# A causal attention block with 16 small heads: the order of its work and its PSUM banks written anew, one value projection moved behind a selection

## The edit

Four things change. `TURNS` is a new string; in it 86 events are "D" where there were 91. The constants of `Course` are new, so that banks and the places of the operand DMAs come out anew. In the prologue the value projection of chunk 3, `("V", 3)`, stands behind the two selections of chunk 2, `("E", 2, 0)` and `("E", 2, 1)`, instead of ahead of them. And a path is added by which ACT copies score banks to SBUF and POOL takes their maxima; its table `OUT_OF` is empty, so it emits no instruction.

```diff
+OUT_OF = {}
+COPIED_OUT = [(n, unit) for n in OUT_OF for unit in ...]
+POOL_MAXIMA = 1.7
...
-            ... (37.0, 1.1, "V", 2), (40.0, 1.1, "V", 3),
-            (44.0, 0.9, "E", 2, 0), (45.0, 0.9, "E", 2, 1), (45.0, 0, "H", 3, 0), ...
+            ... (37.0, 1.1, "V", 2),
+            (44.0, 0.9, "E", 2, 0), (45.0, 0.9, "E", 2, 1), (47.0, 1.1, "V", 3), (45.0, 0, "H", 3, 0), ...
...
-    LOAD, COLUMN, GAP, ENTRY, EXIT = 0.096, 1 / 2400, 0.007, 0.122, 0.082
-    TO_ACT, TO_DVE, TO_PE, ACT_TO_PE = 0.302, 0.181, 0.149, 0.18
-    DVE_FIX, ACT_FIX, M_WORK, O_WORK, PLACED, VFIX = 0.064, 0.05, 0.51, 0.49, 1.25, 0.079
+    LOAD, COLUMN, GAP, ENTRY, EXIT = 0.102, 1 / 2400, 0.020, 0.112, 0.079
+    TO_ACT, TO_DVE, TO_PE, ACT_TO_PE = 0.296, 0.175, 0.140, 0.155
+    DVE_FIX, ACT_FIX, M_WORK, O_WORK, PLACED, VFIX = 0.110, 0.070, 0.55, 0.55, 1.25, 0.100
+    COPIES = {"E": 1.2, "V": 0.5, "X": 0.5}
...
-            self.arrived += (self.loads + LANDED,)
+            self.arrived += (self.loads + LANDED + (g >= 2),)
...
+            if kind in self.COPIES and e[0] > 0:
+                self.act = max(self.act, self.pe) + self.COPIES[kind]
+            if kind == "H" and e[0] > 1:
+                self.act = max(self.act, ready) + 0.55
+            if event == ("T", NC - 1, 1):
+                self.pool = max(self.pool, 52.4)
...
-    "ppppppppppppppAppppppApppAAppApAApMpppAAppApAppApppAAppApAApAppMppppApASASDASSSASSASVSAASDVASVSAVSASDASSASAASSSVADASAASA"
...
-    "SSSSAVadVVccSSSSSSMVbdVVcdSSSSSSecVVddSSfcSSVVOedaeVSgcSSfdSSVbeceSSSVdeVSSgdSSVOeeVVVafObfagdffebgcfefcgdgegffgfgefggg"
+    "pppppppppppppppApppAAppppAApppApApMppppAApAAppAApppAAppApppAApppppppADASASSMSASASVASSVSASADVSSASVSASSASSSAVASSASSASSSSA"
...
+    "cSAOdcSSSAAAVVVSSSSSSMVecadfcVVSSSSSSVObdVaeVddVSScdSSSSgcSedbeVVSSSSfdSOVVcedeSSSSgdafeeVVbffecfVVOagdfgebgcgefdgffegfg"
+    "gfgg"
```

More of the change, by code:

```diff
@@ L72, in products @@
     return [(t, unit[1], c, (t + 1) * TOK) for t in tiles], (0, last * TOK) if len(tiles) == 2 else (last * TOK, None)
+OUT_OF = {}
+COPIED_OUT = [(n, unit) for n in OUT_OF for unit in units(n)[OUT_OF[n][0]:-len(OWN[TASKS[n][2:]]):OUT_OF[n][1]]]
+POOL_MAXIMA = 1.7
 def mask_widths(masked):
@@ L194, in __init__ @@
         self.over_s, self.loads, self.arrived = (None,) * NG, 0.0, ()
-        self.scaling = 0.0
+        self.scaling, self.outs, self.pooled = 0.0, (at, at), 0.0
         self.placed, self.scaled = (0.0,) * NC, (0.0,) * len(TASKS)
@@ L314, in take @@
                     end = self.product(hl, w, ready)
-            self.reduced(end, maxima_time(n, unit))
+            if (n, unit) in COPIED_OUT:
+                self.act = max(self.act, end + self.TO_ACT, self.outs[0]) + 0.09 + 2 * CH / 1200
+                self.give(self.act + self.ACT_TO_PE, self.took)
+                self.pool = max(self.pool, self.act + 0.25) + POOL_MAXIMA
+                self.outs, self.pooled = (self.outs[1], self.pool + 0.1), self.pool + 0.2
+            else:
+                self.reduced(end, maxima_time(n, unit))
             if unit == units(n)[-1]:
-                self.dve += 0.22
+                self.dve = max(self.dve, self.pooled) + 0.22
                 self.due += ((self.dve + self.TO_PE, "M", n),)
@@ L454 @@
 TURNS = (
-    "ppppppppppppppAppppppApppAAppApAApMpppAAppApAppApppAAppApAApAppMppppApASASDASSSASSASVSAASDVASVSAVSASDASSASAASSSVADASAASA"
[L456 to L462, removed]
-    "SSSSAVadVVccSSSSSSMVbdVVcdSSSSSSecVVddSSfcSSVVOedaeVSgcSSfdSSVbeceSSSVdeVSSgdSSVOeeVVVafObfagdffebgcfefcgdgegffgfgefggg"
+    "pppppppppppppppApppAAppppAApppApApMppppAApAAppAApppAAppApppAApppppppADASASSMSASASVASSVSASADVSASSASVSASSASSSAVASSASSASSSA"
+    "AASVSAAVSDAVMAVSASOSAAVSSASSVASSSVAASSVSSAASSSASVADSOSASSAVASAASDVSAASDVASSSAVSAADVADMVSSAASSVASASVSSASSDAVVASASSASSSVSA"
+    "SASSSAVASDAVSASASSVAASSSVSADAVADASAASSSVSASSOVMASASSVASSASSASSSVSASVSSASSAVASSVASASSVSASSSOSAASSVSSASASSAADVASSSVSASASVA"
+    "DVMDADVMAASSVSASSVASADVSSSAASVDASSSAASSVASDAVDAVDASVSSASSAVAASSSVDAVVASSODADOSASADVADAVDAVMDDLVDAASSSVSSSAVSSADVKSSADAVA"
+    "SSDAVSSASSMVADASVASDAVDASASDAVSSASAVSASSVASSSAVMASSVASDAVDADOSASASSVAADSVSSASASVSAASSSVASDAVSSVASSASVSSSADVMASVSADVASSSA"
+    "SODASSVASSAVDSAVASDAVASSSVSASSSVASSSAVVDAASSDAVSASSVASDAVASASSVSADASSSASASOASSVAASDVMSSADVASSAVSSASVASASSVDSAVSSASVDAASV"
+    "SASVASDAVSSASSSOOSADASASSVASADVSASDAVAASSSVASSSAVDAAVDSAVSASSSMVAASSSVDASSSASASVASADVSSSAVSASSAVSSASVASDAVSSSASSVASDSVSA"
+    "DSVSSAASSVASDAVSSASSVMDSSAVSSSSAVSSADVDADVDSSSAVASDSSVMDAVVOSSADVOSSDAVacDSSAVDASSbcDDVSSDVADVDDSSSVMVSASSSVSSSDAVVVDSSc"
+    "cSAOdcSSSAAAVVVSSSSSSMVecadfcVVSSSSSSVObdVaeVddVSSScdSSSSgcSedbeVVSSSfdSOVVcedeSSSSgdafeeVVbffecfVVOagdfgebgcgefdgffegfg"
+    "gfgg"
 )
@@ L472 @@
     last.update((b, e) for b in HELD.get(e, ()))
+OUT = {e[1:]: i for i, e in enumerate(e for e in SCHEDULE if e[0] == "A" and e[1:] in COPIED_OUT)}
 STEP = {e[1:3]: i for i, e in enumerate(e for e in SCHEDULE if e[0] == "S" and e[3] == 0)}
@@ L558, in attention_block @@
         rows = [[rot[:, w, i, :] for w in range(2) for i in range(3)], [cs[:, c, w, :] for c in range(NC) for w in range(2)]]
+        outs = [xT[:, 2 * i:2 * i + 2, :] for i in range(2)]
         onT, resT = [r[0] for r in rows], [r[1] for r in rows]
@@ L589, in attention_block @@
         wq_step = sem("wq_step")
+        copied_out = sem("copied_out")
+        pool_maxima = sem("pool_maxima")
         centre_set = sem("centre_set")
@@ L655, in attention_block @@
                 RELEASE[e] = (turned_copied, 1 + sum(s is turned_copied for s, _ in RELEASE.values()))
+            elif e[0] == "A" and e[1:] in COPIED_OUT:
+                RELEASE[e] = (copied_out, OUT[e[1:]] + 1)
             elif e[0] in RING_EVENTS:
@@ L869, in mask_probs, with slots_of, maxima @@
                                    pattern=[[0, HG], [1, TOK]], channel_multiplier=-1).then_inc(masked, 1)
+            def slots_of(n, unit):
+                _, _, first, end = TASKS[n]
+                return pmax[:, :, unit[3], AREA[n] + PLACE[first, end][unit[2]] * SLOTS + 3 + unit[1]]
+            def maxima(n, unit):
+                at = OUT[n, unit]
+                pool.wait_ge(slots_set, 1)
+                if PRIOR[n] is not None:
+                    pool.wait_ge(nmax_done, PRIOR[n] + 1)
+                pool.wait_ge(copied_out, at + 1)
+                nc.gpsimd.tensor_reduce(slots_of(n, unit), outs[at % 2], AX.X, ALU.max).then_inc(pool_maxima, 1)
             def load_maxima(n):
@@ L886, in _ @@
             for e in SCHEDULE:
+                if e[0] == "A" and e[1:] in COPIED_OUT:
+                    maxima(*e[1:])
                 if e[0] == "M":
@@ L962, in exponentials, with copy_scores @@
                                      scale=float(DK) ** -0.5).then_inc(exp_done, 1)
+            def copy_scores(n, unit):
+                e, at = ("A", n, unit), OUT[n, unit]
+                act.wait_ge(unit_done, UNIT[e])
+                if at == 0:
+                    prep_freed(act, ("V", NC - 1))
+                if at >= 2:
+                    act.wait_ge(pool_maxima, at - 1)
+                nc.scalar.copy(outs[at % 2], unit_banks(e)).then_inc(copied_out, 1)
             def flush_o(n):
@@ L976, in _ @@
             for e in SCHEDULE:
+                if e[0] == "A" and e[1:] in COPIED_OUT:
+                    copy_scores(*e[1:])
                 if copied_by_act(e):
@@ L1040, in row_max @@
                     released(dve, e)
+                    if n in OUT_OF:
+                        dve.wait_ge(pool_maxima, 1 + max(OUT[x] for x in COPIED_OUT if x[0] == n))
                     if n >= 2:
@@ L1148, in _ @@
                     nc.vector.tensor_reduce(wst[:, 0:1], ffn_sb[:, :], AX.X, ALU.max, apply_absolute_value=True).then_inc(wq_step, 1)
-                if e[0] == "A":
+                if e[0] == "A" and e[1:] not in COPIED_OUT:
                     row_max(*e[1:])
```

## What the kernel has to compute

```python
qkv = jnp.einsum('bsd,ed->bse', x, W_qkv)            # B=1, S=2048, D=128
q, k, v = split into 16 heads of 8;  q, k = rope(q), rope(k)
scores = jnp.einsum('bhqd,bhkd->bhqk', q, k) / sqrt(8)
scores = where(causal, scores, -inf)
attn = softmax(scores)
out = jnp.einsum('bhqk,bhkd->bhqd', attn, v) -> (B, S, 128) @ W_o.T
x = layernorm(x + out)
y = x @ int4(kernel) + bias + (x @ a) @ b
return layernorm(x + y)
```

## Baseline

| | |
|---|---|
| median of 3 runs | 437.02 us (436.57 to 438.51) |
| the profiled execution, and its span | 437.25 us, 435.5 us |
| PE busy | 412.0 us, 95% |
| DVE busy | 374.5 us, 86% |
| ACT busy | 313.5 us, 72% |
| POOL busy | 114.6 us, 26% |
| granted PE clock, mean | 0.985 of full speed |

### Profiler output for the unedited kernel

One profiled execution on the slowest core, in us unless ns is written; L12 is line 12 of the kernel. 1 busy time (PEld: TensorE's weight loads), 2 busy tenths in 40 slices (PEclk: granted clock), 3 DMA queues, 4 the chain that ended last, 5 costly groups with the idle time before them and its releaser, 6 DMA issues.

```text
span 435.5 us, 8512 instructions
## 1 busy us (share of the span) xinstructions
PE 412.0 (95%) x3250; PEld 202.5 (47%) x3250; DVE 374.5 (86%) x487; ACT 313.5 (72%) x552; POOL 114.6 (26%) x184
## 2 busy tenths in 40 slices
PE   5999799999999999999999999999999999999992
PEld 2556444354335453465453544444354354436651
DVE  2878889999999989998899999999989977657586
ACT  2454765785776877686877797978786888898761
POOL 8879610202212111212011213003003001205534
PEclk9999889999999999999999999999999999999997
DMA  7522322200000000022200022200000000000011
GB/s 236 187 99 78 133 65 69 74 25 3 0 2 3 2 2 4 2 70 60 75 3 2 6 81 62 59 2 2 2 2 2 2 2 2 3 2 3 3 50 49
DMA packets 12200, 16.57 MB, mean 38 GB/s; under 512 B 2444, under 2 KB 7324, under 8 KB 12160
## 3 DMA queue, kind: packets, MB, share of 16 engines
q1 hardware_dynamic: 11072, 15.75, 11.6%
q0 software_dynamic: 1088, 0.28, 0.4%
HBM read 10.37 MB, written 5.24 MB: 36 GB/s over the span
## 4 chain that ended last, share of the span: by engine, by line
PE 78%; DVE 15%; ACT 4%; issue 2%; DMA 1%; SPq 0%; DVEq 0%; ACTq 0%
PE ps L1296 28%; PE ps L1280 19%; PE ps L1227 17%; DVE pmax L1038 13%; PE ps L1195 3%; ACT probs L961 3%; PE ps L1305 2%; PE ps L1241 2%; PE ps L1237 1%; PE ps L1211 1%; PE ps L1324 1%; PE ps L1201 1%; DMA x_sb<-in_L_attn_x_dram 1%; PE ps L1251 1%; PE ps L1328 1%
## 5 line engine op out<-in xcount | busy, mean ns | idle before, releaser
L1038 DVE TENSOR_REDUCE pmax<-ps 128x2 f32<-128x1024 f32 (+3 forms) x273 | 318.4, 1214 | 35.3 <-PE ps L1227 20.0
L961 ACT ACTIVATE probs<-ps 128x512 f32<-128x512 f32 (+4 forms) x485 | 282.1, 655 | 81.9 <-PE ps L1280 80.8
L1280 PE MATMUL ps<-qS,kS 64*128 64x512 f32 (+3 forms) x664 | 149.9, 404 | 2.8 <-DVE pmax L1038 2.3
L1296 PE MATMUL ps<-probs,vP 128*9 128x512 f32 (+3 forms) x1328 | 146.4, 520 | 0.2
L1227 PE MATMUL ps<-kS,qS 64*128 64x512 f32 (+3 forms) x640 | 137.1, 418 | 6.6 <-DVE pmax L1038 2.3
L1280 PEld LDWEIGHTS ps<-qS,kS 64*128 64x128 f32 x664 | 78.4, 187 | 81.0 <-ACT probs L961 45.6
L1227 PEld LDWEIGHTS ps<-kS,qS 64*128 64x128 f32 x640 | 64.9, 186 | 68.5 <-DVE pmax L1038 29.1
L868 POOL TENSOR_SCALAR_AFFINE_SELECT probs<-probs 128x512 f32<-128x512 f32 x64 | 40.4, 635 | 123.3 <-ACT probs L961 123.2
L877 POOL DMA_DIRECT2D qS<-mrows x34 | 19.6, 578 | 163.5 <-DVE mrows L1058 163.5
L1296 PEld LDWEIGHTS ps<-probs,vP 128*9 128x9 f32 x1328 | 21.1, 88 | 39.2 <-issue 26.8
L1241 PEld LDWEIGHTS ps<-causal_x,ident_x 64*128 64x128 f32 x188 | 17.9, 186 | 0.0
(11 more groups left out here) (120 smaller groups left out, 188.5 us busy)
## 6 DMA issues: line engine op xcount, KB each, us to landing
qS<-q_parts SPq DMA_DIRECT2D x52, 64.0 KB
kS<-k_parts SPq DMA_DIRECT2D x52, 64.0 KB
cs<-rope_tables_dram SPq DMA_DIRECT2D x4, 512.0 KB, 6.7
q_parts<-qp SPq DMA_DIRECT2D x4, 512.0 KB, 2.8
k_parts<-kp SPq DMA_DIRECT2D x4, 512.0 KB, 2.8
x_sb<-in_L_attn_x_dram SPq DMA_DIRECT2D x4, 256.0 KB, 5.8
out_dram<-rot SPq DMA_DIRECT2D x2, 256.0 KB, 2.4
qS<-mrows POOLq DMA_DIRECT2D x30, 8.0 KB, 1.8
```

Source lines behind the costliest of these rows:

```text
L961: nc.scalar.activation(probs[:, J % PRING, heads[0]:heads[-1] + 1:3 - len(banks), lo:hi], src, ACT.Exp, scale=float(DK) ** -0.5).then_inc( ...
L1038: nc.vector.tensor_reduce(dst, src, AX.X, ALU.max).then_inc(unit_free, 1)
L1280: last = nc.tensor.matmul(ps[:, bank, at:at + w], kS[rows, b, j // TPC, hp, (j % TPC) * TOK:(j % TPC + 1) * TOK], qS[rows, b, c, hp, lo:hi ...
L1296: last = nc.tensor.matmul(bank_of(("PV", n, 0))[VW * h:VW * h + VC, lo:hi], vP[:, j, HG * g + h, :], probs[:, J % PRING, h, lo:hi], start= ...
```

## Timing with the edit

Run time stayed within half a per cent, down by 0.49%.

The kernel after takes 435.47 us (median of 20 runs, 434.25 to 436.61), the kernel before 437.34 us (20 runs, 435.97 to 439.97): 1.9 us less by the medians. The ratio is 0.9951, with a 95% interval of 0.9937 to 0.9965. The profiled execution took 434.58 us with a span of 432.8 us.

What follows compares the result with a forecast made beforehand. DVE and PE were taken to share the limit, with PE alone setting the pace from 360 to 402 us; 437.0 - 1.1 (projection) - 1.4 (order and banks) = 434.5 us, range 430.5 to 439.0 us.

Steps and rivals of the forecast that it cites:

- the value projection of chunk 3 moved off the chain: Between the last early scores and the selection of chunk 2: moving it behind takes 1.1 us off the chain.
- the new order and banks: Between 60 and 400 us: closes about a twentieth of DVE's 28.7 us idle before row maxima, 1.4 us.
- Faster by over 0.5%: Whole kernel: time falls by more than 0.5%, chance 0.50.
- the case within 0.5%: Whole kernel: time stays within 0.5% of the kernel before, chance 0.32.
- constants nearer to the intervals: Timing constants for order and banks: should close some of DVE's 28.7 us idle time, within the 1.4 us.
- The clock, taken as a way to lose time: PE, 0.88 from 36 to 64 us: lower clock could do part of slowing to 440.7 us; slower by over 0.5%: 0.18.
- The price of the five fewer paired exponentials: On ACT, busy 142.7 of 180 us: five extra exponentials cost some fixed time off the path, no figure given.

## Looking back

### Why the prediction was right in its sum and wrong in two of its terms

The prediction was 434.5 us, 2.5 us below the kernel before, made of 1.1 us for the value projection of chunk 3 moved off the chain and 1.4 us for the new order and banks. Measured were 435.47 us against 437.34 us, 1.9 us less. That the sum came so near is partly luck: the 1.1 us for the projection did not come, and some 0.8 us from PE's clock, which the sum didn't have, stood in for most of it. Faster by over 0.5% was held likeliest, with a chance of 0.50; the measured 0.49%, by the ratio, lies just inside the case within 0.5%, which was given 0.32.

**The main cause.** The gain has two parts. The one that is shown outright is the new order together with its own banks and DMA places. With extra PE work that kept the clock up around 50 us in both kernels, the old order took 435.82 us and the new one 434.69 us: 1.1 us (1.4 us by the ratios to the kernel before, by their intervals an estimated 0.4 to 2.4 us). Without the added work, the executions with a mean clock of 0.992 or more say the same: a median of 434.69 us in nine of the new order and of 436.1 us in four of the old one. The other part, the remaining 0.8 us of the 1.9 by the medians, goes to the clock; which part is the larger isn't resolved. In the kernel before, PE stood still for nearly half of 46 to 50 us, and its clock then fell to 1.2 GHz for most of 50 to 58 us; giving PE more to do there, and nothing else, took the kernel before from 437.63 to 435.82 us, with the clock up in all six executions. The mean granted clock was 0.992 or more in 9 of 20 executions of the new order, and in 4 of 45 of the old one. So the old order lost some 1.8 us to this, and the new one, by 435.47 against 434.69 us when filled, some 0.8 us, though the intervals of these last two overlap. That the new order keeps the clock up more often because PE stands still less there (busy 3.40 of 4 us instead of 2.18) is argued from the profiles, and one profile speaks against so simple an account: with the projection alone moved, PE was busy 3.01 of 4 us there, and the clock fell to 0.57 all the same. Shown is that added work keeps it up in the old order.

**The order and banks, taken at 1.4 us: the right size, as far as the runs resolve it.** The prediction took a twentieth of the 28.7 us that DVE, between 60 and 400 us, stood idle before its row maxima, and put all of it down to score products; 15.8 us of it ended with those and 11.4 us with the mask products added to them. The idle time fell by 3.6 us, to 25.1 us, but with the clock up only 1.1 us came out. From 36 to 64 us 0.4 us of DVE's work was given back; where the rest went is not shown. What the prediction gave as the reason, constants nearer to the intervals, did not hold: by themselves the new constants gained nothing. The old order with banks by the new timing model took 445.16 us, the new order with banks by the old one 444.79 us. Each is more than 7 us slower than either kernel whole, and in both the score products for the row maxima wait about 18 us for banks that exponentials still read, where the kernels before and after have 15.6 and 10.2 us. That this wait makes the difference wasn't isolated, nor were the banks separated from the DMA places. Gained was a better pair of order and placement.

**The value projection, taken at 1.1 us: this term failed.** It did stand in the chain that ended last, 1.09 us long. But the chain names only the wait that ended last, and the next one stood right behind: between the projection and the selection of chunk 2 stand more score products, which the prediction passed over, and without the projection PE waits for a row maximum of DVE to free their two banks. From the products ahead of all this to the selection it then took 2.14 us instead of 2.26, some 0.1 us less instead of 1.09. With the projection moved alone the time stayed as it was, 437.43 against 437.38 us; with it put back in the kernel after, 435.47 us stayed 435.47 us. Either run by itself leaves room for 1 us; with the trace they leave little.

**The clock, taken as a way to lose time: this had the wrong sign.** The prediction saw the granted clock of 0.88 from 36 to 64 us and named it only as part of a way to lose time. It was a price that the old order already paid, and a few repeated products won it back. The Trainium skill, in "TensorE: Matmul & The Clock Gate", Part 1, says that PE's clock is set by how busy PE has been of late, and that the number of matmuls that one kernel runs at the slow clock differs from run to run. The runs agree: with the added work the mean clock was 0.995 or 0.996, and without it that of the same program lay between 0.985 and 0.995.

**The price of the five fewer paired exponentials** was put off the path at no figure, and none shows: ACT ran 557 instructions instead of 552, and its busy time went from 313.5 to 313.1 us.

### What to carry to other kernels

When an event stands in the chain of waits, look at what the engine would have waited for without it; the gain is the distance to that next wait, not the event's length. Where an order and the placement of its buffers come as a pair, neither can be judged or kept without the other: mixtures of the two solutions took 7.4 to 9.4 us more than the older of them here. And when a stage shows a granted clock below 1.00 behind a stretch of waiting, try idle-time work on PE, and compare the clocks of many executions before a change is given the credit: a few repeated products took 1.8 us off the kernel before, about as much as the whole change.

### What was not expected of the hardware

Adding matmuls made the kernel faster. The repeated transposes and score products raised PE's busy time from 2.18 to 3.37 of 4 us between 46 and 50 us, the clock of the next 8 us stayed at 1.00 instead of 0.58 and 0.57, and the time fell from 437.63 to 435.82 us, a ratio of 0.9962 (0.9949 to 0.9975).
